# Householder stage: the norm from a bank of its own with head and sign computed beside the root, and ScalarE's scaled copy of a graph behind the mean of the same iteration

## The edit

The norm is computed by a product of its own into another PSUM bank, `p_up`, for ScalarE's root; a second product, with the two columns as before, goes to `p_bc` and signals `normhead`, which VectorE waits for. VectorE computes norm2, half head, sign and -|head| before it waits for the root. v and the next xh signal the semaphore with the instruction itself rather than by a separate increment. `scaled` moves from directly behind the root (for graph j - 4) to behind the mean (for graph j - 3), and the one behind the loop goes. The list of semaphores has `normhead` in addition.

```diff
@@ -406,7 +406,8 @@
                 i = k % 2
 
                 pe.wait_ge(S["xcol"], k + 1)
-                mm(p_bc[0:N, 0:2], xh[:, i, 0:1].to_broadcast([N, N]), xh[:, i, :], start=True, stop=True).then_inc(S["norm2"], 1)
+                mm(p_up[0:N, 0:1], xh[:, i, 0:1].to_broadcast([N, N]), xh[:, i, 0:1], start=True, stop=True).then_inc(S["norm2"], 1)
+                mm(p_bc[0:N, 0:2], xh[:, i, 0:1].to_broadcast([N, N]), xh[:, i, :], start=True, stop=True).then_inc(S["normhead"], 1)
                 j = k - LATE
                 if j == 0:
                     pe.wait_ge(S["wloaded"], 16 * WLOADS)
@@ -657,19 +658,18 @@
             for k in range(N - 2):
 
                 act.wait_ge(S["norm2"], k + 1)
-                A(scr[:, 0:1], p_bc[0:N, 0:1], ACT.Sqrt, bias=scr[:, 15:16]).then_inc(S["norm"], 1)
+                A(scr[:, 0:1], p_up[0:N, 0:1], ACT.Sqrt, bias=scr[:, 15:16]).then_inc(S["norm"], 1)
                 j = k - LATE
-                if j >= 4:
-                    scaled(j - 4)
                 if 2 <= j < BESIDE + 2:
                     turned(j - 2)
                 if 0 <= j < BESIDE:
                     mean(j)
+                if j >= 3:
+                    scaled(j - 3)
                 if 1 <= j < BESIDE + 1:
                     centred(j - 1)
                 if 0 <= j < BESIDE:
                     squares(j)
-            scaled(BESIDE - 1)
 
             def cosines(k):
 
@@ -998,37 +998,33 @@
                 put(copy(xh[:, 1 - i, 1:2], ident[0:N, k + 2:k + 3]))
                 norm2, half_head, neg_head, inverse, signed, twice, beta, scaled, turn, direct, across = map(H, range(11))
 
-                dve.wait_ge(S["norm"], k + 1)
-                put(V.reciprocal(inverse, length))
+                dve.wait_ge(S["normhead"], k + 1)
                 both = put(TS(norm2, p_bc[0:N, 0:1], 1e-30, None, ALU.add))
                 half = put(TS(half_head, p_bc[0:N, 1:2], 0.5, None, ALU.mult))
                 put(TS(signed, p_bc[0:N, 1:2], tab["headmin"][:, k:k + 1], tab["headhalf"][:, k:k + 1], ALU.is_ge, ALU.subtract))
-                done(both)
-                put(STT(twice, norm2, inverse, length, ALU.mult, ALU.add))
                 done(half)
                 put(STT(neg_head, half_head, -1.0, half_head, ALU.mult, ALU.min))
-                done(nh[0] - 1)
-                made = put(STT(v, signed, twice, x, ALU.mult, ALU.add))
-                done(made)
-                dve.sem_inc(S["vcol"], 1)
+                dve.wait_ge(S["norm"], k + 1)
+                done(put(V.reciprocal(inverse, length)))
+                done(put(STT(twice, norm2, inverse, length, ALU.mult, ALU.add)))
+                STT(v, signed, twice, x, ALU.mult, ALU.add).then_inc(S["vcol"], 1)
 
                 done(put(STT(twice, twice, neg_head, norm2, ALU.mult, ALU.subtract)))
                 done(put(V.reciprocal(beta, twice)))
+                dve.wait_ge(S["vcol"], k + 1)
                 done(put(TT(scaled, v, beta, ALU.mult)))
 
                 dve.wait_ge(S["rowA"], k + 1)
-                done(put(STT(tA[:, k:N], p_row[0:N, k:N], scaled, Amat[:, k:N], ALU.mult, ALU.add)))
-
+                rotated = put(STT(tA[:, k:N], p_row[0:N, k:N], scaled, Amat[:, k:N], ALU.mult, ALU.add))
+                below = tab["below"][:, k + 1:k + 2]
                 dve.wait_ge(S["rowV"], k + 1)
-                turned = put(STT(junk[:, k:N], tA[:, k:N], beta, p_t[0:N, k:N], ALU.mult, ALU.mult, accum_out=turn))
-                below = tab["below"][:, k + 1:k + 2]
+                put(TT(across, p_t[0:N, k + 1:k + 2], below, ALU.mult))
+                done(rotated)
+                put(STT(junk[:, k:N], tA[:, k:N], beta, p_t[0:N, k:N], ALU.mult, ALU.mult, accum_out=turn))
                 put(TT(direct, tA[:, k + 1:k + 2], below, ALU.mult))
-                put(TT(across, p_t[0:N, k + 1:k + 2], below, ALU.mult))
                 done(nh[0])
 
-                nxt = put(STT(xh[:, 1 - i, 0:1], across, turn, direct, ALU.mult, ALU.add))
-                done(nxt)
-                dve.sem_inc(S["xcol"], 1)
+                STT(xh[:, 1 - i, 0:1], across, turn, direct, ALU.mult, ALU.add).then_inc(S["xcol"], 1)
                 put(STT(Amat[:, k:N], p_t[0:N, k:N], turn, tA[:, k:N], ALU.mult, ALU.add))
                 dve.wait_ge(S["rowQ"], k + 1)
                 done(put(STT(Qt, p_o[0:N, 0:N], scaled, Qt, ALU.mult, ALU.add)))
```

More of the change, by code:

```diff
@@ L192, in build @@
         names = """loaded wloaded chain chainP chainq chainm points xd sturm sturm_half signs_half agree agreed_half agreed signs counted cntread
-            ones deg adjT dinvdiag dinvrow matrix hchain xcol norm2 norm vcol rowA rowV rowQ
+            ones deg adjT dinvdiag dinvrow matrix hchain xcol norm2 normhead norm vcol rowA rowV rowQ
             diagin diagrow vecs vecsT bars barsrow vecsT_sb overlap passin passout final finalT finalT_sb spectrum basis nsq nrt
```

## What the kernel has to compute

```python
def layer(features, A, W1, b1, W2, b2, ...):
    degv = A.sum(axis=0) + A.sum(axis=1) - jnp.diagonal(A)
    dinv = degv ** (-0.5)
    Ln = dinv[:, None] * (jnp.diag(degv) - A) * dinv[None, :]
    _, U = jnp.linalg.eigh(Ln)
    agg = jnp.einsum('vn,bvd->bnd', U, features)
    x = jax.nn.relu(agg @ W1 + b1) @ W2 + b2
    ...                                   # attention over x, batch norm, giving z
    return jnp.einsum('nv,bvd->bnd', U, z) + z

h = relu(layernorm(x)); x = x + layer(h, adj, L0...)
h = relu(layernorm(x)); x = x + layer(h, adj, L1...)
```

## Where the time went without the edit

| what | value |
|---|---|
| time before, median of 3 runs | 3437.06 us (3435.44 to 3438.87) |
| the profiled execution: its own time, its span | 3443.29 us, 3441.5 us |
| busy over the span: PE, DVE, ACT, POOL | 88%, 81%, 42%, 22% |
| products L409, one for each iteration, first and last start | 16.7 us, 469.4 us |
| stretch 270 to 320 us: granted clock; busy PE, DVE, ACT | 1.00; 38.78, 40.30, 39.04 us of 50 |
| stretch 370 to 420 us: granted clock; busy PE, DVE, ACT | 0.59; 47.34, 33.79, 34.28 us of 50 |
| starts of L1015, L1016, L1017, each waiting for the one before (stretch near 301 us) | 300.98, 301.24, 301.44 us |
| L409, two passes, at granted clock 1.0 and 0.5 | 0.37 us, 0.56 us |
| starts of L409 before `mean` begins, ScalarE otherwise idle | 29.95, 33.92 us |
| starts of L409 near 370 us | 368.18, 372.01, 376.36 us |

### Profiler output for the unedited kernel

One profiled execution on the slowest core, in us unless ns is written; L12 is line 12 of the kernel. 1 busy time (PEld: TensorE's weight loads), 2 busy tenths in 40 slices (PEclk: granted clock), 3 DMA queues, 4 the chain that ended last, 5 costly groups with the idle time before them and its releaser, 6 DMA issues.

```text
span 3441.5 us, 51520 instructions
## 1 busy us (share of the span) xinstructions
PE 3026.2 (88%) x12398; PEld 2040.6 (59%) x12398; DVE 2804.8 (81%) x10477; ACT 1434.5 (42%) x4403; POOL 761.3 (22%) x2145
## 2 busy tenths in 40 slices
PE   5777966666644499999999999999999999999998
PEld 4666853333333366666666666666666666666665
DVE  6888679999999788877778778887778787888776
ACT  4777631111124144444444444444444444444443
POOL 1211113333333022221122221222112222222221
PEclk9999667776755699999999999999999999999999
DMA  3223210000001044444444444444444444444444
GB/s 102 84 85 85 73 40 1 1 1 1 1 15 43 30 136 151 150 155 151 152 151 150 155 152 151 153 150 153 153 151 152 150 152 154 151 153 152 147 151 139
DMA packets 408990, 385.71 MB, mean 112 GB/s; under 512 B 34367, under 2 KB 329347, under 8 KB 408691
## 3 DMA queue, kind: packets, MB, share of 16 engines
q1 hardware_dynamic: 408691, 382.41, 35.9%
HBM read 208.74 MB, written 173.54 MB: 111 GB/s over the span
## 4 chain that ended last, share of the span: by engine, by line
PE 70%; DVE 22%; ACT 4%; issue 3%; DMA 0%; SPq 0%; DVEq 0%; ACTq 0%; POOL 0%; POOLq 0%
PE ps_f L610 14%; PE ps_e L566 6%; PE ps_c L587 6%; PE ps_u L603 6%; PE ps_a L577 6%; PE ps_u L604 6%; PE ps_u L584 6%; PE ps_h L572 3%; PE ps_w L597 3%; PE ps_h L592 3%; PE ps_a L557 2%; PE ps_f L393 2%; DVE sb_hist L1273 1%; DVE sb_w_b L1264 1%; PE ps_f L400 1%
## 5 line engine op out<-in xcount | busy, mean ns | idle before, releaser
L1521 DVE STREAM_TRANSPOSE sb_turned_p<-sb_prob 128x512 f32<-128x512 f32 x512 | 549.1, 1113 | 47.7 <-POOL sb_prob L928 19.6
L610 PEld LDWEIGHTS ps_f<-sb_key,sb_x 121*128 121x128 f32 x2048 | 516.5, 323 | 93.9 <-issue 62.3
L772 ACT ACTIVATE sb_prob<-ps_f,sb_nmax 128x256 f32<-128x256 f32 x1024 | 474.7, 471 | 132.1 <-DVE sb_nmax L1553 132.1
L610 PE MATMUL ps_f<-sb_key,sb_x 121*128 121x256 f32 x2048 | 515.7, 395 | 0.4 <-ACT sb_key L801 0.3
L928 POOL TENSOR_TENSOR sb_prob<-sb_prob,sb_rinv 128x512 f32<-128x512 f32 x256 | 267.6, 1045 | 847.2 <-DVE sb_rinv L1531 847.2
L1553 DVE TENSOR_REDUCE sb_nmax<-ps_f 128x4 f32<-128x1024 f32 x256 | 313.4, 1224 | 75.7 <-PE ps_f L610 62.5
L1516 DVE TENSOR_REDUCE sb_phi<-ps_a 128x256 f32<-128x512 f32 x256 | 177.0, 692 | 155.2 <-PE ps_a L577 140.4
L781 ACT ACTIVATE sb_h<-ps_h,sb_b 128x120 f32<-128x120 f32 x256 | 92.5, 361 | 503.3 <-PE ps_h L562 459.2
L584 PE MATMUL ps_u<-sb_x,sb_UTI 120*120 120x512 f32 x512 | 263.2, 595 | 5.5 <-DVE sb_xs L1548 5.5
L1535 DVE TENSOR_TENSOR sb_x<-ps_c,sb_b 120x512 f32<-120x512 f32 x256 | 177.1, 692 | 109.0 <-PE ps_c L587 98.1
L566 PE MATMUL ps_e<-sb_x,sb_gT 121*128 121x512 f32 x512 | 264.5, 599 | 0.4 <-DVE sb_x L1535 0.4
(11 more groups left out here) (476 smaller groups left out, 5990.6 us busy)
## 6 DMA issues: line engine op xcount, KB each, us to landing
prob_dram<-sb_turned_p SPq DMA_DIRECT2D x256, 512.0 KB, 3.0
sb_probT<-prob_dram SPq DMA_DIRECT2D x1024, 128.0 KB, 3.0
sb_xs<-in_x_dram SPq DMA_DIRECT2D x256, 240.0 KB, 3.3
out_dram<-sb_xs SPq DMA_DIRECT2D x128, 240.0 KB, 3.4
hw_dram<-sb_hwo SPq DMA_DIRECT2D x128, 60.0 KB, 1.6
sb_hw<-hw_dram SPq DMA_DIRECT2D x128, 60.0 KB, 2.6
sb_W<-in_L_gnn_W_dram SPq DMA_DIRECT2D x4, 256.0 KB
sb_b<-in_L_gnn_b_dram SPq DMA_DIRECT2D x2, 240.0 KB
```

The costliest lines, as they stand in the source:

```text
L610: last = mm(b_f[:, c * NPOOL:(c + 1) * NPOOL], x2[0:N + 1, Y % XB, c::ROWCH], key[:, Y % 2, :], start=True, stop=True)
L772: e = A(prob[:, Z % 2, c, :], b_f[:, c * NPOOL:(c + 1) * NPOOL], ACT.Exp, bias=nmax[:, Z % 2, c:c + 1], accum_out=rsum[:, Z % 2, c:c + 1])
L1521: V.transpose(turned_p[:, Z % 2, 4 * half:4 * half + 4, :].rearrange("p f (x c) -> p f c x", c=ROWCH), prob[:, Z % 2, :, half * 128:(half ...
```

## On the chip

Run time went up by 0.85%.

The changed kernel took 3466.10 us, the median of 4 runs (3463.47 to 3470.15), against 3437.59 us before in the same comparison (3435.44 to 3438.87). The ratio is 1.0085 with a 95% interval of 1.0067 to 1.0102: 28.5 us slower, well above the 6 us forecast and outside the range.

What follows compares the result with a forecast made beforehand. At full clock a new ring through the moved copy bounds the period, near 0.6 TensorE does. Costs of 8 and 4 us, less 4 to 6 us gained, net about 6 us more: 3443 us, range 3427 to 3453.

Steps and rivals of the forecast that it cites:

- The new ring: Inside one full-clock iteration, root to next root with the copy awaiting W1's last quarter: 3.78 us against 3.68.
- 80 iterations times 0.10 us cost 8 us: Householder iterations at full clock: about 80 periods, each longer by 0.10 us, add 8 us.
- The extra product costs up to 0.2 us in each of some 22 iterations, 4 us: Iterations with the clock near 0.6, where TensorE bounds the period: the second norm product adds 4 us in all.
- The iterations without graphs at both ends gain 4 to 6 us.: Seven iterations gain about 0.5 us each from VectorE's shorter chain, with less elsewhere: 4 to 6 us in all.
- The strongest way to the other side: W1's quarter comes earlier, the copy does not wait; two-iteration ring of 3.58 us, 80 iterations gain 8 us, 3428 us.

## Review

### Why the prediction missed

The changed kernel took 28.5 us more, where 6 were forecast. The main cause of the loss is the place of ScalarE's scaled copy (of a graph's product with W1 out of PSUM), between the mean and the centring, and its price is paid mostly in TensorE's clock, 19 to 21 us by the runs that hold the clock up. With the copy one place later, behind the centring, and all else unchanged, the kernel took 3406.1 us instead of 3466.1; with the copy back behind the root it took 3446.1, which its own comparison cannot tell from the kernel before (ratio 1.0009, 0.9999 to 1.0020). In the place that the change gave it, it waits 0.37 us for the last quarter of the product with W1, and the centring, the squares and the next root wait with it. That makes the period 3.73 us instead of 3.68. With the longer period, and with products that get narrower from iteration to iteration, TensorE's clock falls at 282 us instead of 347 us. From there on TensorE sets the period, and the second product, 0.40 us at that clock, lengthens it further, from 4.29 to 4.61 us.

Point by point:

- **The new ring: root, v, products with v, last quarter of W1, copy, centring, squares, root.** Right as a chain of waits. It was summed to 3.78 us and measured 3.73. The step from reciprocal to the products with v was put at 0.77 us and took 0.73. With the move made alone in the kernel before, where that step is 0.96 us, the period at full clock was 3.97 us. The term "80 iterations times 0.10 us cost 8 us" is, with the clock out of the picture (both products with v over all 120 columns in both kernels), 5.4 us over 106 periods.
- **"The extra product costs up to 0.2 us in each of some 22 iterations, 4 us".** This is the step that failed, twice. The product takes 0.40 us at the lower clock, and the period there rose by 0.32 us, though the table of the profile had the first product at 0.56 us there. And the number of iterations at the lower clock was taken as fixed, as if the clock had a place in the program; it went from 27 to 38. Together with the way the clock comes and goes, the time above the full-clock period rose by 14.2 us in the traces, from 15.7 to 29.9, where the forecast had 4 us for it. Full-width products, which hold the clock at 1.0, take 33.3 us off the changed kernel and 14.6 off the one before.
- **The iterations without graphs at both ends gain 4 to 6 us.** Wrong in sign at the start. The four iterations ahead of the first graph took 17.35 us instead of 17.21: the first gained 0.38 us, and the three behind it lost 0.12 to 0.27 us each. The twelfth iteration starts 1.9 us later than before, of which 0.45 us were there at the first norm product. The norm product takes 0.56 us there in both kernels, as it does at the granted clock of 0.5, though the profile gives 1.00 for this stretch. VectorE, in its order, now waits for the second product before it touches anything: in the changed kernel's fourth iteration the first read of the head idles 0.26 us for it, and the reciprocal starts 1.39 us behind the norm product's start (30.42 to 31.81), against 0.89 before (29.95 to 30.84). The shorter chain behind the reciprocal, 0.72 instead of 0.97 us, does not earn that back. At the other end both kernels are at the lower clock, and the last periods are 4.6 us instead of 4.3.
- **The strongest way to the other side,** that the copy does not have to wait, was a period of 3.58 us and 3428 us. The 3.58 us were not added up from steps. It did not happen in this kernel, but with the copy behind the centring it does: the chain then runs over two iterations as it was named, 3.47 us a period, and the time is 3406 us, since the clock stays up too. The forecast left the clock out on this side as well.

The timeline of the changed kernel in its fourth iteration:

```profile
30.42 0.56 PE L409 MATMUL ps_c<-sb_xh 120*120 120x1 f32 x2 [0.43 <-DVE sb_xh L1027]
...
31.42 0.16 DVE L1002 TENSOR_SCALAR sb_hs<-ps_a 120x1 f32<-120x1 f32 x1 [0.26 <-PE ps_a L410]
...
31.81 0.15 DVE L1008 RECIPROCAL sb_hs<-sb_scr 120x1 f32<-120x1 f32 x1
```

On the clock, the runs show its two levels, 1.2 and 2.4 GHz, here as a granted clock of 0.5 and 1.0 and mixtures; wider products, and in the run with the copy behind the centring a shorter period, kept it at the upper one. The Trainium skill, "TensorE: Matmul & The Clock Gate", section "What's actually happening", says that "the default state is throttled, and activity releases the throttle." By that rule an iteration that does the same work in more time is itself a reason for the lower clock, and within each kind of loop the traces agree: with the second product in the loop, a period of 3.47 us kept the clock at 1.0 until 425 us at least, 3.68 us lost it at 332 us and 3.73 us at 282 us; without the second product, 3.68 us lost it at 347 us and 3.97 us at 68 us. Across the two it does not hold: at 3.68 us a period the second product is more work, and yet the clock fell 13 to 15 us earlier with it (334 us with the product alone added to the kernel before). There is one trace of each kernel, so it is not shown whether that is scatter.

The second product exists because ScalarE reads the norm while VectorE reads the head. The Trainium skill, "PSUM — Partial Sum Buffer", section "PSUM bank collisions raise a hardware error", states that two engines may not access one bank on the same partitions at once, two reads included; no run here shows it.

What stays open: why the clock falls exactly where it does, and how much of the 6 us that the second product cost alone is the mere shift of that place; the runs of the changed kernel with the copy back in its old place ranged over 17 us. VectorE's new order and direct signals were not timed alone. Together with the second product they cost at most about 6 us with the copy in its old place, and with the copy moved they gained 50 us: the kernel before with nothing but the move took 3515.8 us, at 3.97 us a period and 0.96 us from the reciprocal to the products with v, where the changed kernel has 3.73 and 0.73.

### What to carry to other kernels

Before moving an instruction to spare one wait, ask what it will wait for at its new place and which instructions stand behind it in that engine's order: one place further on, the same copy waited for nothing. When TensorE's work in a loop shrinks with the iterations, a longer period can cost the clock as well; sum a change at the lower clock too, and do not take the number of iterations that run at it from the old trace. The added product was free only while TensorE had idle time.

### What the runs showed of the hardware that was not expected

- At full clock, the products with v did not lengthen the period when they were widened: with 120 columns in each, periods stayed at 3.68 and 3.73 us in the two kernels, and the kernels became 14.6 and 33.3 us faster. Columns that nobody reads paid for themselves through the clock.
- A product that streams two columns took 0.40 us of the chain at the lower clock, as much as one with 16 columns (L422 0.40 us). In the trace both have two weight loads of 120 x 120, 0.52 us for the two; that these set the 0.40 us was not tested.
- The clock is not lost for good: with one added product in the kernel before, it ran in a rhythm of four iterations, 4.77, 4.78, 3.87 and 3.67 us, for over 100 us. In the two long ones from 334.3 us on, TensorE was busy 9.47 of 9.50 us at a granted clock of 0.52; the clock then rose, and in the two behind them it was busy 6.39 of 7.60 us at 0.93, after which the clock fell again.
